# Two layers on one core: GpSimd's order of work in the second layer, and the place of the last batch's statistics on VectorE

**Profile.** One profiled execution on the slowest core, in us unless ns is written; L12 is line 12 of the kernel. 1 busy time (PEld: TensorE's weight loads), 2 busy tenths in 40 slices (PEclk: granted clock), 3 DMA queues, 4 the chain that ended last, 5 costly groups with the idle time before them and its releaser, 6 DMA issues.

```text
span 1012.3 us, 23657 instructions
## 1 busy us (share of the span) xinstructions
PE 973.6 (96%) x7956; PEld 673.0 (66%) x7956; DVE 840.8 (83%) x2259; ACT 744.4 (74%) x1998; POOL 776.1 (77%) x959
## 2 busy tenths in 40 slices
PE   5889999999999999999999999999999999899998
PEld 4556665766666666666666666666666676677776
DVE  7989999788879888877787878877788778989995
ACT  5989987666676677766767676766666776889994
POOL 3777768778777787878787878787877565899995
PEclk9999999999999999999999999999999999999999
DMA  8733445243442333233333333433333200111111
GB/s 261 254 111 118 151 129 153 82 131 106 124 118 86 107 119 95 88 106 111 95 96 115 95 95 96 119 100 102 98 95 96 73 2 16 34 47 35 49 55 43
DMA packets 102902, 101.31 MB, mean 100 GB/s; under 512 B 13952, under 2 KB 98560, under 8 KB 102144
## 3 DMA queue, kind: packets, MB, share of 16 engines
q1 hardware_dynamic: 102784, 99.81, 32.6%
HBM read 56.25 MB, written 40.90 MB: 96 GB/s over the span
## 4 chain that ended last, share of the span: by engine, by line
PE 75%; DVE 10%; POOL 6%; ACT 4%; issue 2%; DMA 2%; SPq 0%; DVEq 0%; POOLq 0%; ACTq 0%
PE bank L1713 24%; PE bank L1810 13%; PE bank L1796 12%; PE bank L1827 8%; PE bank L1784 6%; PE bank L1785 5%; PE bank L2014 3%; PE bank L1954 3%; DVE arena L1410 2%; POOL arena L651 2%; DVE arena L1426 2%; POOL arena L714 2%; ACT arena L919 1%; DMA arena<-in_weights 1%; DVE arena L1388 1%
## 5 line engine op out<-in xcount | busy, mean ns | idle before, releaser
L651 POOL TENSOR_SCALAR arena<-arena,rc 128x128 f32<-128x128 f32 (+3 forms) x512 | 278.2, 562 | 176.5 <-DVE rc L1419 175.5
L919 ACT ACTIVATE arena<-arena,nm 128x256 f32<-128x256 f32 (+3 forms) x512 | 283.4, 554 | 109.0 <-DVE nm L1410 104.3
L1410 DVE CUSTOM_DVE_ANT_0 arena<-bank,mask_rows 128x256 f32<-128x256 f32 (+3 forms) x512 | 232.9, 483 | 88.6 <-PE bank L1785 83.4
L1796 PE MATMUL bank<-ident,arena 128*128 128x128 f32 x1280 | 211.8, 278 | 9.7 <-DVE arena L1426 4.4
L1796 PEld LDWEIGHTS bank<-ident,arena 128*128 128x128 f32 x1280 | 150.0, 141 | 68.6 <-DVE arena L1426 29.2
L1785 PE MATMUL bank<-arena 128*128 128x256 f16 (+3 forms) x512 | 152.9, 299 | 0.0
L1810 PE MATMUL bank<-arena 128*64 128x512 f32 (+3 forms) x1024 | 152.0, 439 | 0.0
L1784 PE MATMUL bank<-arena 128*128 128x256 f16 (+3 forms) x512 | 139.9, 300 | 1.5 <-DMA arena<-scr 1.5
L1810 PEld LDWEIGHTS bank<-arena 128*64 128x64 f32 x1024 | 67.8, 136 | 95.0 <-issue 70.6
L1426 DVE COPY arena<-bank 128x512 f32<-128x512 f32 (+3 forms) x256 | 124.6, 487 | 3.3 <-PE bank L1796 2.9
L927 ACT ACTIVATE arena<-bank 128x512 f32<-128x512 f32 (+3 forms) x256 | 108.6, 424 | 14.9 <-PE bank L1796 14.2
(11 more groups left out here) (192 smaller groups left out, 2176.2 us busy)
## 6 DMA issues: line engine op xcount, KB each, us to landing
arena<-scr SPq DMA_DIRECT2D x320, 128.0 KB, 2.7
scr<-arena SPq DMA_DIRECT2D x256, 128.0 KB, 1.7
arena<-in_weights SPq DMA_DIRECT2D x5, 1024.0 KB, 7.8
x_sb<-in_x SPq DMA_DIRECT2D x8, 512.0 KB, 9.4
out<-x_sb SPq DMA_DIRECT2D x16, 256.0 KB, 2.2
xscr<-arena SPq DMA_DIRECT2D x12, 256.0 KB, 3.2
arena<-wh SPq DMA_DIRECT2D x40, 64.0 KB, 2.0
xsh<-xscr SPq DMA_DIRECT2D x6, 256.0 KB, 3.4
```

The lines of the kernel that those rows point to most:

```text
L651: last = pool.tensor_scalar(pr[slot][:, OFF[i]:OFF[i + 1]], pr[slot][:, OFF[i]:OFF[i + 1]], rc[:, slot, i:i + 1], 1.0, ALU.mult, ALU.mult)
L919: act.activation(pr[slot][:, OFF[i]:OFF[i + 1]], pr[slot][:, OFF[i]:OFF[i + 1]], ACT.Exp, scale=-1.0, bias=nm[:, slot, i:i + 1], accum_out ...
L1410: dve.tensor_tensor_reduce(pr[slot][:, OFF[i]:OFF[i + 1]], s_tile[i], mask_rows[:, SQ - P * (i + 1):SQ], -1.0, -MASKED, ALU.add, ALU.min, ...
L1796: last = pe.transpose(banks[5 + h][:, (i - j) * P:(i - j + 1) * P], pr[2 * par + h][:, OFF[i] + j * P:OFF[i] + (j + 1) * P], ident[:])
```

**Timings so far.**

| what | value |
|---|---|
| time, median of 3 (range) | 1014.62 us (1014.4 to 1017.1) |
| the profiled execution's own time, its span | 1014.82 us, 1012.3 us |
| busy: TensorE, VectorE, ScalarE, GpSimd | 96%, 83%, 74%, 77% |
| granted TensorE clock, mean | 0.999 |
| first transposes of the attention matrix (line 1997), rounds -1 to 5 | 861.47, 883.13, 903.64, 922.70, 941.61, 960.52, 979.48 us |
| GpSimd, inverse roots (lines 738 to 751), one batch | 890.48 to 893.41 us; the first three instructions end at 892.06 us |
| GpSimd, a gated addition (lines 721 and 724), round 1 | 895.52 to 897.53 us |
| the same, round 2 | 913.09 to 915.53 us |
| GpSimd, the two low parts behind it (line 714), round 1 | 2.14 us |
| transposes of the normalised rows (line 1919), the start of TensorE's rounds 0, 1, 2 | 871.22, 891.14, 911.81 us |
| key product of round 0, round 1, round 6 (line 1713) | starts 879.22, 899.72, 993.33 us |

**Reference program.**

```python
# second layer, per batch
xn   = (x - mean) / sqrt(var + 1e-5)
left, right = xn @ compare_left, xn @ compare_right          # 256 -> 64
comparison  = left @ right.T / sqrt(256)
attn = (comparison > threshold) * softmax(comparison + gate_bias) @ xn
prev = xn shifted down by one row
xr   = mu_r * xn + (1 - mu_r) * prev
xk   = mu_k * xn + (1 - mu_k) * prev
r    = sigmoid(xr @ W_r.T)
ffn  = r * (relu(xk @ W_k.T) ** 2 @ W_v.T)
x    = x + attn + ffn
```

**Change tried.** On GpSimd, the low parts of mixed rows 2 and 3 go ahead of the first gated addition in every round. The inverse roots leave the middle of rounds 0 and 1: those of batch 6 stand at the end of round -1, those of batch 7 are split, with the power at the end of round 0 and the Newton step at the end of round 1. On VectorE, the four `bn_stats` of batch 7 move from between rounds -1 and 0 into round -1, two ahead of `side_low` and two behind it; the four `bn_aggr` stay.

```diff
-            def inverse_roots(b, turn):
+            def root_tiles(b):
+                return slice(b * NT, b * NT + NT), [nw3[:, i, b * NT:b * NT + NT] for i in range(3)]
+
+            def root_power(b, turn):
...
                 pool.wait_ge(root3_step, base + 2)
                 pool.tensor_tensor(y, t1, halves_neg[:], ALU.pow).then_inc(root3_step, 1)
+
+            def root_step(b, turn):
...
                 pool.wait_ge(root3_step, base + 3)
                 pool.tensor_tensor(t2, y, t1, ALU.mult).then_inc(root3_step, 1)
...
                 mix_low(n + 1, 0)
                 mix_low(n + 1, 1)
-                if 0 <= n < 2:
-                    inverse_roots(NB - 2 + n, n)
                 rows_low(n + 1, 1 - u)
-                add_gated(n, 0)
                 mix_low(n + 1, 2)
                 mix_low(n + 1, 3)
+                add_gated(n, 0)
                 mix_before(n + 2, 0)
                 mix_before(n + 2, 1)
                 add_gated(n, 1)
                 mix_before(n + 2, 2)
+                if n == -1:
+                    root_power(NB - 2, 0)
+                    root_step(NB - 2, 0)
+                elif n == 0:
+                    root_power(NB - 1, 1)
+                elif n == 1:
+                    root_step(NB - 1, 1)
...
+            def tile_sums(tile, tiles):
+                for c in tiles:
+                    dve.bn_stats(st3[:, c, :], x_sb[:, tile + c, :]).then_inc(st3_step, 1)
+
+            def tile_means(tile, turn):
...
                 gate_value(n, 1, u)
+                if n == -1:
+                    dve.wait_ge(x1_done, 2 * NB)
+                    tile_sums(last_rows, (0, 1))
                 side_low(n + 2)
+                if n == -1:
+                    tile_sums(last_rows, (2, 3))
                 gated(n + 1, 2, 1 - u)
...
                 body3(n, n % 2)
                 if n == -1:
-                    row_statistics(NB - 1)
+                    tile_means(last_rows, NB + 2)
```

More of the change, by code:

```diff
@@ L731, in key_low @@
                 pool.tensor_tensor(kkl[:, k, :], kk[:, k, :], kkh[:, k, :], ALU.subtract).then_inc(kkl_done, 1)
-            def inverse_roots(b, turn):
-                tiles, base = slice(b * NT, b * NT + NT), 7 * turn
-                y, t1, t2 = (nw3[:, i, tiles] for i in range(3))
+            def root_tiles(b):
+                return slice(b * NT, b * NT + NT), [nw3[:, i, b * NT:b * NT + NT] for i in range(3)]
+            def root_power(b, turn):
+                tiles, (y, t1, t2) = root_tiles(b)
+                base = 7 * turn
                 pool.wait_ge(st3_step, STAT_STEPS * (b + 4))
@@ L1150, in _ @@
             ROOT_STEPS = 3 + 3 * NEWTON
-            def statistics(tile, turn):
+            def tile_sums(tile, tiles):
+                for c in tiles:
+                    dve.bn_stats(st3[:, c, :], x_sb[:, tile + c, :]).then_inc(st3_step, 1)
+            def tile_means(tile, turn):
                 base = STAT_STEPS * turn
-                for c in range(NT):
-                    dve.bn_stats(st3[:, c, :], x_sb[:, tile + c, :]).then_inc(st3_step, 1)
                 for c in range(NT):
@@ L1161, in statistics @@
                 dve.wait_ge(st3_step, base + STAT_STEPS)
+            def statistics(tile, turn):
+                tile_sums(tile, range(NT))
+                tile_means(tile, turn)
             def roots(tiles, turn, parts=range(NEWTON + 1), bank=None):
@@ L1602, in final @@
                 last.then_inc(o3_done, 1)
+            last_rows = (NB - 1) * NT
             def body3(n, u):
```

**Effect.** About level: a run takes 0.26% less time than it did.

The changed kernel took 1012.44 us, the median of 16 runs (1011.75 to 1015.23), against 1015.03 us for the kernel before (16 runs, 1014.28 to 1017.71). The ratio is 0.9974 with a 95% interval from 0.9966 to 0.9981: a gain of 2.6 us. The profiled executions span 1009.9 us after and 1012.3 us before, 2.4 us apart, and in both the granted clock is 0.999, so the difference can be looked for in the order of the work. The gain is 0.26%.

The account below looks back on a forecast made before the run. TensorE was taken to bound the second layer, so only its gaps could be won: 1.05, 0.73, 1.6 and 1.2 us make 4.6 us, less 0.3 us for what is delayed, giving 1010.3 us, range 1009.2 to 1012.4 us.

Parts of the forecast that it names:

- the case to which it gave 0.16: Whole kernel: a time within 0.3% of the kernel before, chance 0.16, against 0.80 faster and 0.04 slower.
- The gaps to be closed: TensorE, second layer, rounds 0, 1 and 6: four gaps of 1.05, 0.73, 1.6 and 1.2 us, 4.6 us together, should vanish.
- the rounds that had no gap: TensorE, rounds 2 to 5: they repeat in 18.91 us almost without a gap, so nothing can be won there.
- The danger that the prediction named: GpSimd, fourth low part: about 1.0 us waiting for ScalarE's high part in a steady round, with 1.04 us to spare.
- each low part comes 2.4 us earlier: GpSimd, each round: low parts finish 2.4 us earlier, the gated addition, and a further 2.9 us in rounds 0 and 1.
- The price of the statistics: VectorE, round -1: two statistics of 0.7 us delay transposes that another TensorE gap of 0.63 us follows; almost no loss.
- The two gaps of round 0: TensorE, round 0: gaps behind VectorE's statistics and GpSimd's low parts, counted separately as 1.05 and 0.73 us.

**Why the prediction was half right.**

The prediction said 1010.3 us with a range from 1009.2 to 1012.4 us; the kernel took 1012.44 us, at the slow edge. The prediction started from 1014.62 us for the kernel before; set against that, the measured ratio of 0.9974 gives 1012.0 us. The direction was right, and the gain was 2.6 us where 4.3 us were forecast. It gave 0.80 to a faster kernel and 0.16 to a time within 0.3% of the kernel before; the gain was 0.26%, so the case to which it gave 0.16 came.

**The gaps to be closed were right.** The prediction added four gaps in TensorE's work in the second layer (1.05 us behind VectorE's statistics, 0.73, 1.6 and 1.2 us behind GpSimd's low parts, 4.6 us together). All four waits vanished. In the profiled executions round 0 gave 2.1 us for the 1.8 us forecast and round 6 1.3 us for 1.2 us. With the new order of the low parts kept only where TensorE had waited at the end (round 6) and the old order elsewhere, the kernel took 1010.46 us, by the ratio 4.9 us less than the kernel before in the same comparison (interval 3.7 to 6.2 us); its trace accounts for 4.1 us. That is about the forecast gain.

**The main cause of the smaller gain: GpSimd's new order held up VectorE's mixing.** The mixing is the instruction that adds the two terms of a mixed row. The prediction took the rounds that had no gap as fixed at 18.9 us and asked only whether GpSimd would be late. That was the step that failed: it put the cost of the new order on VectorE at nothing. In the changed kernel the rounds 2 to 5 took 19.1, 19.4, 18.9 and 19.4 us: 1.2 us lost. Round 1 gave back 0.8 us where 1.6 us were forecast, and the last stretch of the span lost 0.4 us, with a wait of 0.37 us for ScalarE that also stands in the kernel with the new order in round 6 alone. Those are together 2.4 us. VectorE's mixing, which reads two SBUF tensors, rose from a median of 746 to 1174 ns, where GpSimd's instructions now began ahead of it and not behind it. VectorE writes the gated tiles (the attention matrix after the threshold) behind it; ahead of round 3 they came about 0.95 us later in the round, and the transposes of the normalised rows on TensorE, which need the banks of these tiles, waited. With the old order put back in all rounds and the rest of the change kept, rounds 2 to 5 took 18.9 us each and the median was 747 ns. With the new order kept and the mixing replaced by an instruction of like length that reads one tensor, they took 18.9 us each as well, and the kernel 1010.59 us. So it is the meeting of the two engines' instructions, not the order as such; and a shortage of VectorE's time whatever the order is ruled out by the old order.

**The danger that the prediction named came, and cost nothing by itself.** It said that GpSimd might wait for ScalarE's high part of the fourth mixed row, by about 1.0 us a round. GpSimd waited at most 0.5 us for it and 2.0 us in all from 880 us on, and from there on no other engine waited for GpSimd's low parts. In the run with the one-tensor instruction GpSimd waited 6.9 us there and the rounds were still 18.9 us. What the wait did was to help to shift GpSimd's work by some 0.3 us in the round, into the mixing; no run took the wait away alone. The same passage has a slip: it says that each low part comes 2.4 us earlier, the length of the gated addition ahead of it, but in round 1 of the kernel before that addition took 2.0 us (895.52 to 897.53 us). All the waits vanished even so.

**The price of the statistics was right.** The prediction counted almost nothing for the two statistics ahead of the gated tiles, since TensorE stood before another wait just behind. The wait at the attention matrix's transposes of round -1 grew from 0.66 to 1.10 us, and the next one shrank from 0.63 to 0.18 us.

**The two gaps of round 0 were one behind the other.** The prediction counted 1.05 us behind VectorE's statistics and 0.73 us behind GpSimd's low parts apart. Both were there to be won, but only together, as the end of GpSimd's chain counted: with the statistics moved alone, the wait for the gated tile vanished, the wait for GpSimd grew to 1.84 us and the kernel took 1014.86 us, not to be told from before (ratio 0.9984 to 1.0003), with the key product at 879.11 against 879.22 us. The statistics' 1.0 us came in because the roots left GpSimd's chain at the same time: with statistics and roots moved and the old order of the low parts, round 0 was 19.1 us long, as in the changed kernel.

What stays open: the half microsecond that round 1 keeps in the kernels with the old order (19.4 us). It was gone (18.9 us) with the one-tensor instruction, and in the kernel with the old order throughout two of that stretch's four mixings took about 1.2 us (at 886.1 and 900.2 us), where the same two took about 0.75 us in later rounds. That points to the same contention, shifted by the roots in that round, but no run isolated it. The path to the last stretch's 0.4 us was not followed either: it is gone with the old order and with the one-tensor instruction. In the one-tensor run VectorE's cast was shorter too and the replacement wrote less, so how much of the relief belongs to the second tensor read is not measured.

**What to carry to other kernels.**

An engine that has slack does not have free order: here, moving a GpSimd instruction by a few tenths of a microsecond decided whether GpSimd or VectorE lost 0.8 us, where VectorE's instruction reads two SBUF tensors. Before reordering GpSimd, list which two-tensor instructions of VectorE it will meet, and compare the least, the median and the largest duration of these lines, because this loss stands inside busy time and in no list of waits. Do not stop at two-tensor instructions: the cast, with one, also changed its length (1.58 to 1.00 us). Apply a new order only in the rounds where a wait ended last (here round 6), and test two gaps in a row for a common end before adding them up.

**What the runs showed of the hardware that was not expected.**

The same `scalar_tensor_tensor` of 128x512 f32 from SBUF took 741 ns at the least and 1766 ns at the most, and its median went from 746 to 1174 ns, with the mixing's place in VectorE's program unchanged; with only GpSimd's order of the low parts put back it was 747 ns. A beginning 0.05 us ahead of GpSimd's subtraction or 0.12 us behind it made the difference between 0.74 and 1.52 us. A reduction of 128x608 f32 from one SBUF tensor stayed between 773 and 781 ns under the same GpSimd work. GpSimd's subtraction of 128x512 had a median of 1.54 us beside the two-tensor mixing and 1.09 us without it, in a kernel where the cast of 128x1024 from f32 to f16 on VectorE also fell from 1.58 to 1.00 us.
